# The list's steps of the first sum: from inside their block, one buffer, to beside the blocks, two buffers

### What does this kernel compute?

```python
h = jnp.maximum(_layernorm(x, axis=-1), 0.0)
msgs = h[src]                                            # 103125 rows of 64
x = x + jax.ops.segment_sum(msgs, dst, num_segments=3125)  # <- the first sum
h = jnp.maximum(_layernorm(x, axis=-1), 0.0)             # the next layer starts from it
...
```

### Which lines change?

The steps get both buffers (`est[p]`, `rows[p]`, `at[p]`, `hot[p]`) and semaphores for each. Step n is now worked beside block n whatever block it belongs to, and its target block is looked up when the sum is added to `x`. SP loads the entries of step b + 2 at the end of block b; GpSimd loops over pairs of steps and waits only for the one-hots of step n - 2; TensorE sums step b - 1 after six units of block b; DVE adds it at the end of its picks of block b. Bank 6 is freed when the three parts are added, no longer after the step's sum. The steps beyond the blocks (GpSimd now does two for each of `pairsA` turns) run in a loop of their own behind the last block. The diff without the declarations of semaphores:

```diff
--- before.py
+++ after.py
@@ -473,7 +473,7 @@
                 self.hot = sem(f"{name}_hot")
                 self.summed = sem(f"{name}_summed")
 
-        pass0, pass3 = Pass("sum", 1), Pass("gat", 2)
+        pass0, pass3 = Pass("sum", 2), Pass("gat", 2)
         g_T = sem("g_T")
         g_Tc = sem("g_Tc")
         g_tgte = sem("g_tgte")
@@ -599,6 +599,15 @@
             sp.wait_ge(s_z0, 1)
             load_cells(0, 0)
 
+            def load_est(n, p):
+
+                sp.wait_ge(s_estP, n + 1)
+                sp.wait_ge(s_estD, n + 1)
+                load_step(n, p, s_est[p])
+
+            for p in range(2):
+                load_est(p, p)
+
             def picks_out(b, p, last=False):
                 if not last:
 
@@ -606,23 +615,26 @@
                     sp.sem_inc(aside, 1)
                     sp.wait_ge(s_pick, b * UNITS + UNITS)
                     load_cells(b + 1, 1 - p)
-                first = of_block(sp, first_i, b, 0)
-                end = of_block(sp, end_i, b, 1)
-                with sp.Fori(first, end) as step:
-                    sp.wait_ge(s_estP, step + 1)
-                    sp.wait_ge(s_estD, step + 1)
-                    load_step(step, 0, s_est)
                 sp.wait_ge(s_kept, b * UNITS + (UNITS + 3))
                 sp.dma_start(picks[bass.ds(b * P, P), :], pick_d[p][:]).then_inc(s_pickst[p], 16)
                 sp.wait_ge(s_packed, b + 2)
                 sp.dma_start(parts[bass.ds(b * P, P), :], part_st[p]).then_inc(s_attrst[p], 16)
                 sp.dma_start(attrs[bass.ds(b * P, P), :], attrE[p][:].rearrange("p t f -> p (t f)")
                              ).then_inc(s_attrst[p], 16)
+                if not last:
+                    load_est(b + 2, p)
 
             with sp.Fori(0, (NB - 1) // 2) as i:
                 for p in range(2):
                     picks_out(i * 2 + p, p)
             picks_out(NB - 1, 0, last=True)
+            pairs0 = pairs_of(sp)
+            with sp.Fori(0, pairs0 - NB // 2) as i:
+                for p in range(2):
+                    load_est(i * 2 + (NB + 1 + p), p)
+            for p in range(2):
+                sp.wait_ge(s_est[p], pairs0 * 16 + 16)
+                sp.sem_inc(aside, 1)
 
 
             sp.wait_ge(s_packed, NB + 1)
@@ -788,17 +800,19 @@
             pool.wait_ge(s_z0, 1)
             nc.gpsimd.iota(node_no, [[1, NBK * P]], base=0, channel_multiplier=0).then_inc(s_node_no, 1)
             pairsA = pairs_of(pool)
-            steps0 = of_block(pool, end_i, NB - 1, 1)
             pool.wait_ge(s_tab0, 16)
-            with pool.Fori(0, steps0) as step:
-                pool.wait_ge(s_est, step * 16 + 16)
-                pool.wait_ge(pass0.summed, step + 1)
-                pool.sem_inc(aside, 1)
-                nc.gpsimd.tensor_copy(at[0][:], est[0][:, :, C_SRC]).then_inc(pass0.idx, 1)
-                pool.wait_ge(pass0.idx, step + 1)
-                pool.sem_inc(s_estP, 1)
-                for t in range(SLOTS):
-                    gather(table0, rows[0], FEAT, at[0], t, pass0.landed[0])
+            with pool.Fori(0, pairsA) as i:
+                for p in range(2):
+                    n = i * 2 + p
+                    pool.wait_ge(s_est[p], i * 16 + 16)
+
+                    pool.wait_ge(pass0.hot, n + 1)
+                    pool.sem_inc(aside, 1)
+                    nc.gpsimd.tensor_copy(at[p][:], est[p][:, :, C_SRC]).then_inc(pass0.idx, 1)
+                    pool.wait_ge(pass0.idx, n + 1)
+                    pool.sem_inc(s_estP, 1)
+                    for t in range(SLOTS):
+                        gather(table0, rows[p], FEAT, at[p], t, pass0.landed[p])
 
 
             pool.wait_ge(s_hblk, NBK)
@@ -963,8 +977,17 @@
             pairsA, turns = pairs_of(pe), parts_of(pe)
 
 
-            def turned(b, p):
+            def listed_sum(n, p):
+                pe.wait_ge(pass0.hot, n + 3)
+                for q in range(Q):
+                    mm = nc.tensor.matmul(bank[7][:, 0:FEAT], hot[p][:, q, :], rsum[:, q, :],
+                                          start=(q == 0), stop=(q == Q - 1))
+                mm.then_inc(pass0.summed, 1)
+
+            def turned(b, p, first=False):
                 for u in range(UNITS + 2):
+                    if u == 6 and not first:
+                        listed_sum(b - 1, 1 - p)
                     if u < UNITS:
                         pe.wait_ge(s_pick, b * UNITS + (u + 1 + UNITS))
                         pe.wait_ge(s_kept, b * UNITS + (u + 1))
@@ -987,19 +1010,13 @@
                                                   zp[:, t // RANKS * GROUP + half, 0:3 * FEAT],
                                                   start=(n == 0), stop=(n == NH - 1))
                 mm.then_inc(s_sumE, 1)
-                nc.tensor.matmul(bank[7][:, 0:FEAT], identb[:], zerosb[:, 0:FEAT], start=True, stop=False,
-                                 skip_group_check=True)
-                first = of_block(pe, first_i, b, 0)
-                end = of_block(pe, end_i, b, 1)
-                with pe.Fori(first, end) as step:
-                    pe.wait_ge(pass0.hot, step + 1)
-                    for q in range(Q):
-                        mm = nc.tensor.matmul(bank[7][:, 0:FEAT], hot[0][:, q, :], rsum[:, q, :],
-                                              start=False, stop=False, skip_group_check=True)
-                    mm.then_inc(pass0.summed, 1)
 
             pe.wait_ge(s_z0, 1)
-            whole(pe, turned)
+            turned(0, 0, first=True)
+            whole(pe, turned, first=1)
+            with pe.Fori(0, pairsA - NB // 2) as i:
+                for p in range(2):
+                    listed_sum(i * 2 + (NB - 1 + p), p)
 
             pe.wait_ge(s_w1, 80)
             with pe.Fori(0, NBK // 2) as i:
@@ -1399,11 +1416,10 @@
 
             for credit, amount in ((s_pick, UNITS), (s_turned, UNITS), (s_packed, 1), (s_kept, 3), (s_sumE, 2), (s_pickst[0], 16),
                                    (s_pickst[1], 16), (s_attrst[0], 32), (s_attrst[1], 32), (e_partfree, 2), (s_sumfree, 1),
-                                   (s_estP, 1), (s_estD, 1), (m_used, PER_TURN), (m_msg, BASE), (m_sum, BASE), (m_kept, BASE), (s_dinit[1], 1), (s_ranked, 2),
+                                   (s_estP, 2), (s_estD, 2), (pass0.hot, 2), (m_used, PER_TURN), (m_msg, BASE), (m_sum, BASE), (m_kept, BASE), (s_dinit[1], 1), (s_ranked, 2),
                                    (s_next, BASE), (s_win, BASE), (s_taken, BASE), (s_found, BASE),
                                    (e_got, 2 * EUNITS), (e_kept, EUNITS), (e_val0, 2), (e_val1, 2), (e_attrfree, 2), (e_summed, 2)):
                 dve.sem_inc(credit, amount)
-            dve.sem_inc(pass0.summed, 1)
             for turn in range(2):
                 dve.sem_inc(s_dsum[turn], SLOTS)
                 dve.sem_inc(s_lo[turn], len(BANKS[turn]))
@@ -1797,44 +1813,58 @@
 
             def added(b):
 
-                end = of_block(dve, end_i, b, 1)
                 xb = x[:, bass.ds(b, 1), :].rearrange("p a c -> p (a c)")
                 dve.wait_ge(s_sumE, b + 3)
                 for part in range(3):
-                    V.tensor_tensor(xb, xb, bank[6][:, (2 - part) * FEAT:(3 - part) * FEAT], ALU.add)
-                    dve.drain()
-                dve.wait_ge(pass0.summed, end + 1)
-                V.tensor_tensor(xb, xb, bank[7][:, 0:FEAT], ALU.add).then_inc(s_sumfree, 1)
-
-            def listed(b):
-
-                first = of_block(dve, first_i, b, 0)
-                end = of_block(dve, end_i, b, 1)
-                with dve.Fori(first, end) as step:
-                    dve.wait_ge(s_est, step * 16 + 16)
-                    dve.wait_ge(pass0.summed, step + 1)
-                    V.tensor_copy(row_loc[:, bass.ds(step * Q, Q)],
-                                  est[0][:].rearrange("p (q k) w -> p q k w", k=K)[:, :, 0, C_LOCAL])
-                    V.tensor_copy(srcL[:, bass.ds(step * SLOTS, SLOTS)], est[0][:, :, C_SRC])
-                    dve.drain()
-                    dve.sem_inc(s_estD, 1)
-                    one_hots(step, 0)
-                    dve.wait_ge(pass0.landed[0], step * (16 * SLOTS) + 16 * SLOTS)
-                    V.tensor_reduce(rsum[:], rows[0][:, :, 0:FEAT].rearrange("p (q k) c -> p q c k", k=K), AX_X, ALU.add)
-                    dve.drain()
-                    dve.sem_inc(pass0.hot, 1)
-
-            def cells_of(b, p, first=False):
+                    add = V.tensor_tensor(xb, xb, bank[6][:, (2 - part) * FEAT:(3 - part) * FEAT], ALU.add)
+                    if part < 2:
+                        dve.drain()
+                add.then_inc(s_sumfree, 1)
+
+            def listed_added(n):
+                xb = x[:, bass.ds(block_at(n), 1), :].rearrange("p a c -> p (a c)")
+                dve.wait_ge(pass0.summed, n + 1)
+                V.tensor_tensor(xb, xb, bank[7][:, 0:FEAT], ALU.add)
+
+            def listed(n, p, i):
+
+                dve.wait_ge(s_est[p], i * 16 + 16)
```

(40 more changed lines are left out.)

### What does the profiler show before the change?

The page is one execution under the profiler, slowest core; times in us unless marked ns, Lnnn a source line. Parts: engine busy times, 40 slices in busy tenths (PEclk is TensorE's granted clock), DMA queues, the critical chain, the costliest instruction groups (busy, mean ns, idle before and its releaser), DMA issues.

```text
span 7755.1 us, 171446 instructions
## 1 busy us (share of the span) xinstructions
PE 4767.6 (61%) x54765; PEld 4234.3 (55%) x54844; DVE 4537.4 (59%) x12020; ACT 2578.4 (33%) x8926; POOL 3450.1 (44%) x3472
## 2 busy tenths in 40 slices
PE   4555554556577777776646665666566566656665
PEld 3444444455436666665536655566566556555665
DVE  4555554444424444444147775777577757776776
ACT  1111111244410000000005653556365536554564
POOL 4777776644327766661004332343233323333332
PEclk6555556677656667676877776777677667766776
DMA  5111111255422222222543323232332333233332
GB/s 195 24 23 23 24 23 21 43 120 115 109 103 82 66 78 69 73 69 71 179 125 83 84 77 52 76 83 69 59 83 75 61 68 84 80 47 79 81 84 37
DMA packets 524391, 581.03 MB, mean 75 GB/s; under 512 B 333405, under 2 KB 404754, under 8 KB 501810
## 3 DMA queue, kind: packets, MB, share of 16 engines
q1 hardware_dynamic: 416434, 483.69, 20.5%
q0 software_dynamic: 107776, 95.21, 8.9%
HBM read 427.12 MB, written 151.50 MB: 75 GB/s over the span
## 4 chain that ended last, share of the span: by engine, by line
PE 26%; DVE 24%; issue 12%; DVEq 11%; ACT 9%; POOL 9%; DMA 7%; SPq 2%; ACTq 0%; POOLq 0%
ACT room L1345 6%; PE bank L1060 6%; POOL cells L763 6%; PE bank L1041 4%; DVE room L2036 3%; DVE acc L2062 3%; PE bank L1142 3%; DVE room L2047 2%; DVEq L2063 2%; POOL rows L783 2%; DMA room<-dense 2%; ACT rel_more L1362 2%; DVEq L1774 2%; DMA rows<-table,at 2%; PE bank L1071 1%
## 5 line engine op out<-in xcount | busy, mean ns | idle before, releaser
L783 POOL DMA_INDIRECT rows<-table,at x1600 | 1558.7, 974 | 2942.9 <-ACT at L1319 1633.7
L1142 PE MATMUL bank<-zp,pick 128*128 128x66 bf16 x27375 | 1071.9, 206 | 236.5 <-ACT room L1333 122.7
L1142 PEld LDWEIGHTS bank<-zp,pick 128*128 128x128 fp8e4 x27375 | 1054.2, 106 | 289.5 <-issue 282.0
L1345 ACT ACTIVATE room<-room,exE 128x64 f32<-128x64 f32 x4625 | 1124.9, 392 | 16.5 <-DVEq L2063 16.5
L763 POOL DMA_INDIRECT cells<-chunkA,chunk_at x806 | 842.1, 1045 | 396.4 <-issue 293.0
L1164 PE MATMUL bank<-rel_more,hot 128*128 128x162 f32 x2600 | 654.6, 439 | 266.1 <-ACT rel_more L1362 266.1
L1164 PEld LDWEIGHTS bank<-rel_more,hot 128*128 128x128 f32 x2600 | 620.5, 301 | 273.5 <-issue 144.2
L1116 PE MATMUL bank<-newmax,edge_y 128*128 128x2 f32 x540 | 131.8, 349 | 670.5 <-DVEq L2130 670.5
L1116 PEld LDWEIGHTS bank<-newmax,edge_y 128*128 128x128 f32 x540 | 120.2, 310 | 704.2 <-DVEq L2130 704.2
L2036 DVE TENSOR_TENSOR room<-room 128x1458 f32<-128x1458 f32 x625 | 461.9, 739 | 39.4
L1333 ACT COPY room<-bank 128x462 f32<-128x462 f32 x750 | 332.5, 508 | 350.8 <-PE bank L1142 349.9
(11 more groups left out here) (378 smaller groups left out, 9572.1 us busy)
## 6 DMA issues: line engine op xcount, KB each, us to landing
pick<-picks SPq DMA_DIRECT2D x150, 1168.0 KB, 6.8
room<-dense SPq DMA_DIRECT2D x75, 800.0 KB, 4.3
attrE<-attrs SPq DMA_DIRECT2D x125, 314.5 KB, 2.8
picks<-pick SPq DMA_DIRECT2D x25, 1168.0 KB, 4.5
rows<-table,at POOLq DMA_INDIRECT x1600
est<-sortedA SPq DMA_DIRECT2D x165, 150.0 KB, 5.0
dense<-room SPq DMA_DIRECT2D x25, 832.0 KB, 3.6
dense<-room SPq DMA_DIRECT2D x25, 768.0 KB, 3.6
```

Source lines behind the costliest of these rows:

```text
L783: nc.gpsimd.indirect_dma_start(buffer[:, t, 0:width], None, table, bass.IndirectOffsetOnAxis(ap=index[:, t:t + 1], axis=0)).then_inc(lande ...
L1142: mm = nc.tensor.matmul(unit_at[p][u][:, k * GW:(k + 1) * GW], pick[p][:, n, :], zp[:, t // RANKS * GROUP + half, part * GW:(part + 1) * G ...
L1345: ins = nc.scalar.activation(inner[:, 0:FEAT, t], rowsE[p][:, t, 0:FEAT], ACT.Copy, scale=exE[p][:, t * HEADS + 1:t * HEADS + 2])
```

### How fast was the old version?

| what | value |
|---|---|
| time, median of 3 runs | 7778.17 us (7776.28 to 7780.58) |
| the profiled execution's own time | 7756.81 us |
| its span | 7755.1 us |
| PE / PEld busy | 4767.6 us (61%) / 4234.3 us (55%) |
| DVE / ACT / POOL busy | 4537.4 us (59%) / 2578.4 us (33%) / 3450.1 us (44%) |
| DMA, mean over the span | 75 GB/s |

### What was predicted before the run?

The prediction took the loop from entries' load through gathers to block n + 1 as the bound, with a block at 14.6 us: 7778 - 226 for the blocks + 10 for the tail = 7562 us, range 7528 to 7604.

### Did it help?

Change in run time: -2.5%.

The changed kernel took 7579.32 us in the median of four runs (7572.58 to 7582.39), against 7777.91 us before: a ratio of 0.9745, 95% interval [0.9731, 0.9758], or 198.6 us less. The forecast was 7562 us, range 7528 to 7604.

What follows compares the result with a forecast made beforehand.

Steps and rivals of the forecast that it cites:

- Main cause: First sum: DVE stands 12.7 us each block before reducing the gathered rows; gathering during the block before removes that wait.
- What held the gathers back before: First sum, kernel before: GpSimd starts a step's ten gathers only once the block before is summed, issuing from 1799.91 to 1813.10.
- The loop that was to bound the new block: First sum: entries' load, gathers, landing, DVE and block n + 1, some 41 us in three blocks, 13.7 us each.
- That allowance: First sum: with transfers at a share near 0.85, a block was put at 14.6 us, above the loop's 13.7 us.
- The gain of the blocks: First sum: blocks fall from some 24 us to 14.6 us, giving 24 x 9.4 = 226 us.
- The tail: End of first sum: GpSimd and DVE do a 26th step, SP waits for two more loads; some 10 us back.
- The clock: First sum: PE takes 14.4 us a block at mean clock 0.71, less if the clock rises as gaps close; unsized.
- The way to the other side: First sum: crowded transfers slow each other, a block stays at 24 us, kernel 7798 us; chance of slower 0.02.

### Why was the prediction right, and where it was off?

The forecast was 7562 us, in a range of 7528 to 7604; the kernel took 7579.3 us, and the gain was 198.6 us for the 216 forecast.

**Main cause: shown.** A block had cost 24 us because VectorE stood 12.7 us of it, in the mean, for the gathered rows of the block's step, and with it TensorE's next block. The second buffer lets the entries be loaded and the gathers begin before the step ahead is reduced. With the changed order but one buffer for entries, indices and rows the kernel kept only 21.4 us of gain (7734.4 us, ratio 0.997); with both buffers and TensorE's sum put back to the end of its block it kept all of it (7548.2 us, ratio 0.9735, beside 0.9754 for the changed kernel). And in the kernel before, leaving out nine of the ten gathers brought it to 7546.9 us, a ratio of 0.9726, without any change of order. VectorE's wait for the rows fell from 317.1 to 106.7 us, TensorE's gap between blocks from 9.17 to 1.41 us. The buffers of the entries, the indices and the rows were taken away together, so which of them matters most is not shown, only argued from the chain.

**What held the gathers back before: two things, of which the forecast named one.** It said that GpSimd starts a step's gathers only once the block before is summed. In the trace of before that is what GpSimd waited for in 10 of 25 steps; in the other 15 it waited longer, for the entries, which are loaded behind the stores of the block before (us in total, times, longest):

```profile
POOL at L797 <- DMA est<-sortedA: 172.0, 15, 13.5
...
POOL at L797 <- PE bank L997: 78.4, 10, 9.6
```

The block whose times the forecast read was one of the 15: GpSimd had stood 10.47 us for the entries, and the sum had been done since 1797.05. The two waits mostly alternate, and 24 us is a mean of unlike blocks: through most of the stage a block of 18 to 19 us from start to start is followed by one of 28 to 30 us, and VectorE stood some 7 us for the rows of one step and 17 to 18.5 us for those of the next; only a few in the middle, among them the one read, take near 24 us. The change removes both waits, so the forecast's outcome does not hang on the difference.

**The loop that was to bound the new block: its parts too small, and it did not bind alone.** The forecast took the loop from the end of block n - 2 over the load of the entries (7 us, a guess), the gathers and their landing (13.2 + 5.2 us) and VectorE (2 us) to block n + 1 (12 to 15 us): 41 us in three blocks, 13.7 us each, raised to 14.6 for the crowded transfers. The trace of the changed kernel, in means over the blocks: 9.4 us from the end of block n - 2 to the cast, 19.1 us from the cast to the reduction, 3.0 us to the first turn of block n + 1, and 13.7 us for that block. That is 45.2 us for the 41 of the forecast. That a third of it, 15.1 us, is the measured block of 15.08 proves nothing: the four parts follow each other without a gap from the end of one block to the end of the third after it, so they add up to three blocks whatever sets the pace. What the parts show is where the forecast was short. A piece of the chain of waits of the changed kernel (start and length in us):

```profile
1649.52 1.03 SPq L622
1650.88 5.39 DMA est<-sortedA
...
1657.91 0.95 POOL rows L795
...
1671.31 0.95 POOL rows L795
...
1684.48 7.50 DMA rows<-table,at
1692.01 1.29 DVE rsum L1839
```

The entries come behind the stores of the block, then the gathers of two steps one right behind the other, then 7.50 us until the rows are there. The largest miss is the entries' 9.4 us for the guessed 7: it is 2.4 us until the load is issued behind three stores, which the forecast left out, and 7.0 us from there to the cast, as guessed. But in 11 of the 26 steps GpSimd did not stand for the entries at all; it made the cast when the ten gathers before were issued. It stood in 15 steps, 40.4 us in all. So the block of 15.1 us is GpSimd's own 13.5 us for a step and 1.6 us, in the mean, of waiting for entries. Where the loads of cells and entries are issued ahead of the stores this wait is gone (0.1 us in 24 steps): the block fell to 13.5 us and the kernel to 7527.1 us, a ratio of 0.9704. That also shows that the busy DMA engines did not hold the block, as their share rose from 0.86 to 1.01, as the profile counts it, between 1545 and 1805 us.

The forecast's loop of 13.7 us was raised to 14.6 for crowded transfers without a working. That allowance was lucky: it covered most of what the loop's terms lacked. Without it the forecast would have been some 7541 us, still in its range.

**The gain of the blocks, forecast as 24 times 9.4 us, 226 us: 23 us too large.** The blocks gave 203.3 us. From the third block on each gave 8.9 us, not 9.4 (22 x 0.5 = 11 us); the other 11 us are the first two blocks, which went from 44.0 to 36.2 us, 7.8 us for the 18.8 us that 9.4 us each would give. There VectorE still stood 10.5 us for the first step's rows, whose gathers could not start ahead of the first block.

**The tail, forecast to take back 10 us: about right.** It took back 6.8 us. The 26th step is there: its rows landed 14.8 us after its last gather, behind the last stores. The delay of the next weights' load (issued at 1911.17 us instead of 2097.31, so now after the last sum and not before it) cost nothing that can be seen: behind the first sum the two traces run within 0.3 us of each other for 1400 us.

**The clock: it rises, and is a small part.** The forecast left it open ("less if the clock rises"). The granted clock went from 0.71 to 0.86 of full speed, and TensorE's time for a block only from 14.82 to 13.74 us, 1.1 of the 8.9 us. It still falls to 1.2 GHz, mostly at the longer gaps: after gaps of 0.7 us or less a block took 12.4 us in the mean (10 blocks), after gaps of 1.8 us or more 15.1 us (9 blocks), near the 14.8 us of before. The Trainium skill ("TensorE: Matmul & The Clock Gate", "What's actually happening") says that the default state is throttled and activity releases it. The trace agrees, with a clock of 1.00 through 180 us where nine of the ten gathers were left out and the gaps were 0.3 us.

**The way to the other side (crowded transfers slow each other until a block is back at 24 us, and the kernel at 7798 us): did not come.** Transfers closer together did slow each other a little (the cells' landing went from 8.1 to 10.0 us in the median, cast to reduction from 17.7 to 19.1 us), nowhere near the 9 us that would have kept a block at 24.

### What carries over to other kernels?

When each engine has time to spare and yet all wait, follow one item through the whole loop, from the load's issue to the release of its buffer, and count how many blocks the loop spans; the sum over that number is a forecast of the block's time, and a second buffer pays by raising the number. Afterwards such a sum always comes out right, so it is not a proof; look at each part for whether the engine stood there or was busy. Here the forecast terms were short by 1.4 us of 15, more than half of it in one load, whose place behind three stores was left out. Take more than one block before you take a mean for the rule: here 24 us was mostly the mean of 18 and 30. Look also at what stands ahead of a load in its issuing engine's order: moving two loads ahead of a block's stores gave another 0.4 to 0.5% without any new buffer.

### What did the runs show of the hardware?

TensorE lost the clock around gaps of about 1.4 us between blocks. Windows of the changed kernel around one of them, 1722.3 to 1723.6 us:

```profile
1705.00:1722.00 17.00, 15.45 (x211) 14.51 (x209) 11.22 (x47) 15.22 (x30) 9.55 (x11) 1.00 0.80 170
1722.00:1724.00 2.00, 0.63 (x8) 0.25 (x5) 1.11 (x7) 1.04 (x2) 1.39 (x3) 1.00 0.74 258
1724.00:1729.00 5.00, 3.52 (x29) 3.06 (x29) 4.84 (x26) 2.56 (x6) 3.78 (x5) 0.69 1.00 306
1729.00:1737.00 8.00, 8.00 (x112) 7.90 (x110) 3.55 (x17) 7.22 (x14) 5.74 (x7) 0.98 0.79 99
```

The clock is 1.00 up to and in the gap, 0.69 in the stretch behind it, where TensorE also stands 1.48 us for bank 6 and has only the first turns to do, and 0.98 again once it works without a break. The block that starts there took 14.2 us, 1.8 us over the mean 12.4 us of the blocks behind short gaps: more than the gap's own length. But the gap is not all of it. In two of the ten blocks behind short gaps, those that start at 1634.1 us (gap under 0.3 us) and 1798.8 us (gap under 0.5 us), the granted clock was 0.50 from 1637.2 to 1640.6 and from 1801.0 to 1804.4 us all the same, and they took 14.4 and 14.1 us; each had stood 1.5 to 1.6 us for bank 6 shortly before. Other blocks stood as long for bank 6 and kept the clock, so which of the two costs it, and when, these traces do not settle.

With the loads issued ahead of the stores the DMA engines' share reached 0.94 to 0.97 at 187 to 192 GB/s. Of the packets of that kernel between 1560 and 1840 us, 99,676 of 116,322 were under 512 B (486 B in the mean of all). The Trainium skill ("DMA: Bandwidth & Descriptors", "Why small descriptors are slow (HBM only)") names a fixed overhead of each packet as one reason why small ones are slow. The trace agrees in so far as the engines were full at about half of the 353 GB/s that the changed kernel moved in its first 100 us, at a share of 0.98 and 1814 B a packet in the mean; but no run here changed the packets' size, so how much of the half is due to it is open.
